# A graph transformer layer: one gather per tile of edges into a ring, and a copy to each item's slot

## What was changed

GpSimd gathers each tile of edges once, 1,564 gathers with one of padding, into `tkv`, a ring of 16 tiles. SyncE then copies the ring's rows to each item's part of `kvr` (now 3 slots of a group) with a transfer from SBUF to SBUF. SyncE reads from a small record per group which ring slots the four items use and how many gathers must have been issued; a gather waits for the landing of the gather four before it, and for every second gather GpSimd reads how many groups must have used the ring's slot. One attribute transfer of four whole tiles serves a group, and since two items may share a tile, TensorE makes four products of 128 columns, each with the block of `we4` that the record names. All loops of the stage are written out instead of turning. The first stage makes the new records and no longer gathers the sources per item. `val` has 13 buffers instead of 16, `onehot` 15.

```diff
+KNOWN = 4
+VR = LAG + 1
+HR = LAG + 3
+TR = 16
+KR = 3
+AR = 3
+ATTR_AHEAD = 2
...
             @block.gpsimd
...
-                for c in range(NC):
-                    at = bass.IndirectOffsetOnAxis(ap=ti[:, c:c + 1], axis=0)
-                    G.indirect_dma_start(out=si_i[:, c, :], out_offset=None, in_=src_dram, in_offset=at).then_inc(si_in, 16)
...
+        tkv = sb("tkv", [P, TR, 2 * D])
+        kvr = sb("kvr", [P, KR, GI, 2 * D])
+        araw = sb("araw", [P, AR, GI, A])
...
+        def numbers(engine, waiter, n, lo, hi, least, most):
+
+            j, g = n // GB, n % GB
+            waiter.wait_ge(rec_in[j % BR], 16 * (j // BR + 1))
             return nc.values_load_multi_w_load_instructions(
-                brow[0:1, bass.ds(GI * n, GI)], engines=[engine], min_val=0, max_val=NB - 1,
...
+                rec[0:1, j % BR, g, lo:hi], engines=[engine], min_val=least, max_val=most,
...
         @block.sync
...
-                wait(sp, at_ps, n - SLOTS + 1)
-                blocks = blocks_of(EngineType.SP, n)
...
-                    sp.dma_start(araw[:, s % SLOTS, i, :], table[bass.ds(tile * P, P), :]).then_inc(attr_in[s % SLOTS], 16)
...
+            def load_attr(n):
...
+                wait(sp, at_ps, n - AR + 1)
+                first = numbers(EngineType.SP, sp, n, 0, 1, 0, NB - 1)[0]
...
+                sp.dma_start(araw[:, n % AR, :, :], table[bass.ds(tile * P, GI * P), :].rearrange("(i p) a -> p i a", i=GI)
+                             ).then_inc(attr_in[n % AR], 16)
+
+            def copy_rows(n):
+
+                wait(sp, alpha_done, n - KR + 1)
+                slots = numbers(EngineType.SP, sp, n, 2 * GI, 3 * GI, 0, TR - 1)
+                need = nc.sync.value_load(rec[0:1, n // GB % BR, n % GB, GI:GI + 1], min_val=KNOWN + 1, max_val=NTG + KNOWN + GI)
+                sp.wait_ge(issued, need)
                 for i in range(GI):
...
+                    sp.dma_start(kvr[:, n % KR, i, :], tkv[:, bass.ds(slots[i], 1), :].rearrange("p a f -> p (a f)")).then_inc(kv_in[n % KR], 16)
...
+            for n in range(NG):
+                j, s = n // GB, n % GB
+                load_attr(n + ATTR_AHEAD)
+                copy_rows(n)
...
         @block.gpsimd
...
-                batch = ((erec_in[jj], 16 * (turn + 1)),) if s % GB == 0 else ()
-                wait_apart(pool, setup, (alpha_done, n - SLOTS + 1), *batch)
-                for i in range(GI):
-                    t = GI * (s % GB) + i
-                    nc.gpsimd.indirect_dma_start(
-                        out=kvr[:, s % SLOTS, i, :], out_offset=None, in_=kv_dram,
-                        in_offset=bass.IndirectOffsetOnAxis(ap=erec[:, jj, t:t + 1], axis=0)).then_inc(kv_in[s % SLOTS], 16)
...
+            def landed(t):
+                pool.wait_ge(tile_in[t % TR], 16 * (t // TR + 1))
+
+            for t in range(NTG):
+                j, u = t // BI, t % BI
...
+                if t % 2 == 0 and t + 1 >= TR:
+
+                    gone = t + 1 - TR
+                    groups = nc.gpsimd.value_load(free[0:1, gone // BI % SR, gone % BI:gone % BI + 1], min_val=1, max_val=NG)
+                if t >= KNOWN:
+                    landed(t - KNOWN)
+                if groups is not None:
+                    pool.wait_ge(k_done, groups)
+                nc.gpsimd.indirect_dma_start(
+                    out=tkv[:, t % TR, :], out_offset=None, in_=kv_dram,
+                    in_offset=bass.IndirectOffsetOnAxis(ap=sidx[:, j % SR, u:u + 1], axis=0), engine_sem=issued).then_inc(tile_in[t % TR], 16)
...
         @block.tensor
...
+                tiles = numbers(EngineType.PE, pe, n, GI + 1, 2 * GI, 0, GI - 1)
                 pe.wait_ge(at_sb, n + 1)
                 wait(pe, v_done, n)
-                T.matmul(p_e[:], at[:], we4[:].rearrange("a i c -> a (i c)"), start=True, stop=True).then_inc(e_ps, 1)
...
+                T.matmul(p_e[:, 0:D], at[:], we4[:, 0, :], start=True, stop=True)
+                for i in range(1, GI):
+                    last = T.matmul(p_e[:, i * D:(i + 1) * D], at[:], we4[:, bass.ds(tiles[i - 1], 1), :].rearrange("a i c -> a (i c)"),
+                                    start=True, stop=True)
+                last.then_inc(e_ps, 1)
```

More of the change, by code:

```diff
@@ L39 @@
 NG = NI // GI
-SLOTS = 4
-RING = 2 * GB
 LAG = GB + GB // 2
+NTG = NT + 1
+NTB = -(-NTG // BI)
+KNOWN = 4
[5 more added lines that the diff above has]
+ATTR_AHEAD = 2
+SR = 7
+BR = 5
+RW = 12
 PAD = 1 << 14
@@ L137, in index_and_nodes @@
         cpx = sb("cpx", [NC, 2, 4, H, CW])
-        bti = sb("bti", [NC, P], I32)
+        tmin = sb("tmin", [P, NC], I32)
+        slot = sb("slot", [P, NC], I32)
+        slotf = sb("slotf", [P, NC])
+        lastb = sb("lastb", [P, NC], I32)
+        lasti = sb("lasti", [P, NC], I32)
+        lastg = sb("lastg", [P, NC], I32)
+        freef = sb("freef", [P, NC])
+        rect = sb("rect", [NC, P // GI, RW], I32)
+        tile0 = sb("tile0", [NC, P // GI])
+        freet = sb("freet", [NC, P], I32)
         cap = sb("cap", [1, 1])
-        erec = sb("erec", [P, NC, 4, 2 * BI], I32)
+        srct = sb("srct", [P, NC, P], I32)
+        ndlt = sb("ndlt", [P, NC, P])
         PARTS = ((0, 2), (2, 4), (4, CB))
@@ L174, in index_and_nodes @@
             MID = 4
-            TR = -(-NC // 4)
+            TQ = -(-NC // 4)
             @block.sync
@@ L372, in _ @@
                 V.tensor_copy(ti[:], tf[:]).then_inc(ti_ready, 1)
+                link(V.tensor_scalar(tmin[:], tf[:], float(NTG - 1), None, ALU.min))
+                link(V.tensor_scalar(slot[:], tmin[:], TR - 1, None, ALU.bitwise_and))
+                V.tensor_copy(slotf[:], slot[:]).then_inc(fields, 1)
+                link(V.tensor_scalar(lastb[:], dt_i[:, :, P - 1], 7, None, ALU.arith_shift_right))
+                link(V.tensor_tensor(lasti[:], lastb[:], iint[:], ALU.add))
+                link(V.tensor_scalar(lastg[:], lasti[:], 2, None, ALU.arith_shift_right))
+                V.tensor_scalar(freef[:], lastg[:], 1.0, None, ALU.add).then_inc(fields, 1)
                 for m in range(CB, AHEAD):
@@ L479, in _ @@
                 for which in range(2):
-                    for m in range(TR):
+                    for m in range(TQ):
                         w = min(4, NC - 4 * m)
[L482 to L485, removed]
+                        act.wait_ge(tr_ps, which * TQ + m + 1)
+                        pv = p_tr[(which * TQ + m) % 2][:, 0:w * P].rearrange("e (c t) -> e c t", c=w)
+                        to = (ndlt if which else srct)[:, 4 * m:4 * m + w, :]
+                        S.activation(to, pv, ACT.Copy).then_inc(tr_sb, 1)
                 with act.Fori(MID, PAIRS - 1) as turn:
@@ L524, in _ @@
                 for which, table in ((0, si), (1, ndl[:])):
-                    for m in range(TR):
-                        bank = which * TR + m
+                    for m in range(TQ):
+                        bank = which * TQ + m
                         wait(pe, tr_sb, bank - 1)
@@ L530, in _ @@
                         last.then_inc(tr_ps, 1)
-                T.transpose(p_i[0:NC, 0:P], bf[:], ident[:]).then_inc(small_ps, 1)
+                pe.wait_ge(fields, 2)
+                for f, field in enumerate((bf, tf, slotf, freef)):
+                    last = T.transpose(p_r[0:NC, f, :], field[:], ident[:])
+                last.then_inc(small_ps, 1)
                 pe.wait_ge(cp_ready, 2)
                 for d in range(2):
-                    pe.wait_ge(small_sb, 1 + d)
+                    wait(pe, small_sb, d)
                     T.transpose(p_i[0:NC, P * (1 + d):P * (2 + d)], cp[:, d, :], ident[:]).then_inc(small_ps, 1)
@@ L578, in edges @@
         one = sb("one", [1, 1])
+        idle = sb("idle", [1, KNOWN + GI])
         cpr = sb("cpr", [1, 2, 2, H * CW])
@@ L609, in edges, with blocks_of, behind, draining @@
         block = ctx.enter_context(nc.Block())
-        def blocks_of(engine, n):
+        def numbers(engine, waiter, n, lo, hi, least, most):
+            j, g = n // GB, n % GB
+            waiter.wait_ge(rec_in[j % BR], 16 * (j // BR + 1))
             return nc.values_load_multi_w_load_instructions(
-                brow[0:1, bass.ds(GI * n, GI)], engines=[engine], min_val=0, max_val=NB - 1,
[L615 to L630, removed]
+                rec[0:1, j % BR, g, lo:hi], engines=[engine], min_val=least, max_val=most,
+                skip_runtime_bounds_check_because="made by the first stage within these bounds")[1]
+        def blocks_of(engine, waiter, n):
+            return numbers(engine, waiter, n, 0, GI, 0, NB - 1)
+        def behind(n):
+            j = n // GB - 1
+            return j if 0 <= j < NBATCH else None
+        def draining(n):
+            return n >= NG
+        def sum_bank(n, i):
+            banks = (p_e, p_qd) if draining(n) and n % 2 == 1 else p_ag
             return banks[i // 2][:, (i % 2) * 256:(i % 2) * 256 + H * CW]
@@ L641, in copy_tail, with load_items, load_record, load_sources @@
```

(269 more changed lines are left out.)

199 lines of the change are left out of this document (91 added, 108 removed).

## What the kernel has to compute

```python
h = relu(layernorm(x))
q, k, v = (h @ Wq + bq), (h @ Wk + bk), (h @ Wv + bv)      # each (12500, 4 heads, 32)
e  = (edge_attr @ We).reshape(-1, 4, 32)
kj, vj = k[src] + e, v[src] + e                            # one row per edge
alpha = einsum('ehc,ehc->eh', q[dst], kj) / sqrt(32)
ex = exp(alpha - segment_max(alpha, dst)[dst])
alpha = ex / (segment_sum(ex, dst)[dst] + 1e-16)
out = segment_sum(vj * alpha[:, :, None], dst).reshape(12500, 128) + (h @ Wskip + bskip)
return x + out + gelu(gelu(out @ W1 + b1) @ W2 + b2)
```

## Baseline

| | us |
|---|---|
| median of 3 runs | 2400.79 (2398.26 to 2402.34) |
| span of the profiled execution | 2405.1 |
| busy in the span: TensorE / VectorE / ScalarE / GpSimd | 1883.3 / 1896.5 / 1641.6 / 1708.3 |
| first gather of the edge stage, last gather starts | 159.5, 2280.2 |
| DMA engines' busy share, 157 to 2,290 us | 0.47 |

### One profiled run, no edit

The page is one execution under the profiler, slowest core; times in us unless marked ns, Lnnn a source line. Parts: engine busy times, 40 slices in busy tenths (PEclk is TensorE's granted clock), DMA queues, the critical chain, the costliest instruction groups (busy, mean ns, idle before and its releaser), DMA issues. The chain is left out here.

```text
span 2405.1 us, 59954 instructions
## 1 busy us (share of the span) xinstructions
PE 1883.3 (78%) x11541; PEld 1311.3 (55%) x11542; DVE 1896.5 (79%) x4847; ACT 1641.6 (68%) x5236; POOL 1708.3 (71%) x1755
## 2 busy tenths in 40 slices
PE   6777777877787778777777888787878777877869
PEld 2334555655565555555555555565556555555544
DVE  7767877887787878778877887788878787877866
ACT  4455776776677677767666776677667667776736
POOL 5327777777777777777777777777777777777714
PEclk9898999999999999999999999999999999999979
DMA  8866444444444444444444444444444444444428
GB/s 238 236 176 183 123 117 121 118 120 119 121 118 120 118 121 117 119 118 119 119 119 122 119 121 118 121 119 119 117 122 118 118 119 121 119 117 119 111 79 244
DMA packets 425639, 312.84 MB, mean 130 GB/s; under 512 B 280975, under 2 KB 370556, under 8 KB 425078
## 3 DMA queue, kind: packets, MB, share of 16 engines
q0 software_dynamic: 81984, 225.10, 32.8%
q1 hardware_dynamic: 343350, 85.12, 16.0%
HBM read 279.20 MB, written 34.48 MB: 130 GB/s over the span
## 5 line engine op out<-in xcount | busy, mean ns | idle before, releaser
L713 POOL DMA_INDIRECT kvr<-kv_rows,erec x1664 | 1614.4, 970 | 507.8 <-issue 494.7
L1009 PE MATMUL p_e<-we,at 128*128 128x512 f32 x832 | 483.3, 664 | 416.5 <-DVE val L844 413.2
L839 DVE TENSOR_TENSOR kvr<-kvr,p_e 128x512 f32<-128x512 f32 x416 | 283.9, 683 | 381.2 <-DMA kvr<-kv_rows,erec 248.1
L1020 PEld LDWEIGHTS p_qd<-qt,st 128*128 128x128 f32 x3328 | 428.7, 200 | 244.0 <-issue 243.3
L904 ACT ACTIVATE onehot<-iota_f,erec 128x128 f32<-128x128 f32 x1664 | 526.4, 389 | 8.6 <-DMA erec<-item_edges 8.6
L1020 PE MATMUL p_qd<-qt,st 128*128 x3328 | 489.1, 292 | 0.0
L1043 PE MATMUL p_ag<-wv,onehot 128*128 128x132 f32 x3280 | 462.7, 283 | 26.1 <-DVE acc L741 16.3
L741 DVE TENSOR_TENSOR acc<-acc,p_ag 128x132 f32 x1640 | 457.6, 279 | 32.2 <-PE p_ag L1043 22.3
L1043 PEld LDWEIGHTS p_ag<-wv,onehot 128*128 128x128 f32 x3280 | 416.3, 195 | 38.5 <-DVE acc L741 26.4
L933 ACT ACTIVATE wv<-val,ex 128x33 f32<-128x33 f32 x1664 | 394.7, 313 | 8.9 <-issue 8.9
L1009 PEld LDWEIGHTS p_e<-we,at 128*128 128x128 f32 x832 | 128.5, 194 | 497.0 <-issue 403.1
(11 more groups left out here) (147 smaller groups left out, 1297.4 us busy)
## 6 DMA issues: line engine op xcount, KB each, us to landing
kvr<-kv_rows,erec POOLq DMA_INDIRECT x1664
araw<-in_edge_attr_dram SPq DMA_DIRECT2D x1536, 16.0 KB
kv_rows<-nodes SPq DMA_DIRECT2D x13, 896.0 KB, 4.4
skip<-skip_rows SPq DMA_DIRECT2D x24, 256.0 KB, 3.4
x<-in_x_dram SPq DMA_DIRECT2D x24, 256.0 KB, 3.7
out_dram<-res SPq DMA_DIRECT2D x24, 256.0 KB, 2.7
skip_rows<-nodes SPq DMA_DIRECT2D x13, 448.0 KB, 5.7
xs<-in_x_dram SPq DMA_DIRECT2D x29, 128.0 KB, 3.4
```

The source lines that it names most:

```text
L713: nc.gpsimd.indirect_dma_start(out=kvr[:, s % SLOTS, i, :], out_offset=None, in_=kv_dram, in_offset=bass.IndirectOffsetOnAxis(ap=erec[:, j ...
L839: V.tensor_tensor(kpart, kpart, pe_, ALU.add).then_inc(k_done, 1)
L1009: T.matmul(p_e[:], at[:], we4[:].rearrange("a i c -> a (i c)"), start=True, stop=True).then_inc(e_ps, 1)
L1020: last = T.matmul(p_qd[:, i * P:(i + 1) * P], st[:, i, :], qt[:, bass.ds(blocks[i], 1), :].rearrange("p a d -> p (a d)"), start=True, stop ...
```

## Forecast, written ahead of the run

GpSimd's gathers were taken to bound the edge stage: 2,401 us, less 127 for 100 fewer gathers, plus 30 for filling and ring stalls, gives 2,304; predicted 2,305 us, range 2,245 to 2,520.

## On the chip

Change in run time: +8.5%.

The kernel after takes 2,604.45 us (median of four runs, 2,598.26 to 2,611.08) against 2,400.56 us: a ratio of 1.085 with a 95% interval of 1.083 to 1.087, about 204 us slower. The profiled execution has a span of 2,596.5 us. The edge stage now runs from about 157 to 2,480 us, 190 us longer; the output stage keeps its length.

What follows compares the result with a forecast made beforehand.

Steps and rivals of the forecast that it cites:

- a way of about three steps: Edge stage, before the first group and after each gather: landing known four gathers later, then the copy; some 10 us.
- 20 us for stalls of the ring: Edge stage: an allowance of 20 us added to the forecast time for stalls of the ring of 16 gathered tiles.
- Fewer gathers: GpSimd in the edge stage: 1,564 gathers for 1,664, so 127 us less on the engine taken as limiting.
- The strongest way to slower: Edge stage: slots come back after 24 us, a gather takes 1.5 us, kernel about 2,640 us; slower had chance 0.35.
- the 0.85 that was foreseen: DMA queues in the edge stage: copying 218 MB again raises their busy share from some 47% to some 85%, lengthening landings.
- TensorE's register reads: TensorE before its products: more reads than today's 0.58 us a group for block numbers, for which it has room.

## Looking back

### Why the prediction was wrong

The kernel took 2,604 us, 85 us above the upper end of the predicted range (2,245 to 2,520 us), and slower where a gain of about 96 us was forecast.

**The main cause: SyncE became the limiting engine.** It now makes four copies per group of four items, with the register reads that say from which ring slots and after which gather. Its instructions run one after the other and came to 5.55 us a group with 0.08 us of waiting, where it had 1.87 us of waiting in 5.1 us before. Without that waiting it is 5.47 us, and 416 groups of it are 2,276 us of the edge stage's 2,323 us. With two more register reads a group on SyncE and not one more transfer the kernel took 3,046 us; with the group's attribute transfer issued by ScalarE in place of SyncE it took 2,325 us, though the copied rows then landed no sooner (3.03 us after their issue for 2.79). Where SyncE hardly waited, the change of its own work times 416 groups comes near the change of the time: 453 us for the two reads (442 measured), 133 us for one longer read of five numbers (123), 50 us less for copies of half the bytes (69 less).

**The step that failed.** The prediction gave the stage to GpSimd and counted SyncE's copies only as a way of about three steps, some 10 us of filling at the start; that they take SyncE's time in every group was not in the sum. Its 20 us for stalls of the ring became 332 us of GpSimd's idle time beyond its own issue (778.5 less 446.7 us), since the slots came free at SyncE's pace. An engine that issues transfers does not show in the busy shares, and its waits were not looked at. The page before would have warned but not given the size: an attribute transfer took SyncE 0.34 us to issue, a read of four numbers 0.30 us. With one transfer and two reads a group more at these prices and the old work of 3.25 us SyncE would have come to about 4.4 us (an estimate, with 0.2 us for each transfer's register work and pauses). A copy of 128 rows from the ring took 0.53 us to issue, 0.19 us more.

**Fewer gathers: right, and worth about what was said.** The prediction took 127 us off for 100 gathers. With the attributes issued by ScalarE, GpSimd's gathers took 1,509.7 us and 453.0 us of their own issue, 1.255 us each: 146 us less than before for all of them. The kernel came to 2,325 us, 81 us below the kernel before. The rest went mostly to GpSimd's other idle time, waits for the ring's slots and for landings, which grew from 13 to 74 us. The predicted 2,305 us is nearly the time of that kernel. Whether GpSimd alone limits it was not settled: GpSimd is in gathers or their issue for 96% of the stage there, but SyncE waits only 0.36 us a group, and making SyncE's read longer cost 84 us.

**The strongest way to slower: a good number from a wrong reason.** It said that a busier DMA would bring ring slots back late, so that a gather takes 1.5 us and the kernel 2,640 us. Gathers did come every 1.47 us, and GpSimd did wait for the slots (312 us). Landings did lengthen too, from 1.8 us after the end of a gather before the change to 2.3 us after it (medians, 300 to 2,100 us), but half a microsecond is little in a round of 16 gathers. The slots were late because the copies were issued late. Letting a tile be known one gather earlier changed the time by 0.3%, and halving the copies' bytes, which brought the DMA engines from 0.72 to 0.61 busy, gave 2.6%, most of it by shorter register reads on SyncE. The 0.72 is less than the 0.85 that was foreseen, as the longer stage spreads the same bytes; with the attributes on ScalarE, when the stage was 2,048 us long, it was 0.81.

**TensorE's register reads: right for this kernel.** It was to have room for them. They grew from 0.33 to 1.29 us a group, yet TensorE waited 423 us for VectorE ahead of the edge products. With the attributes on ScalarE that wait was 35 us, so little of the room was left once SyncE was spared.

The Trainium skill, in "DMA: Bandwidth & Descriptors", section "Issuing engines are not separate DMA queues", says that issuing from several engines saves only the sequencer's time to start a transfer, "which is usually small relative to the DMA itself". The first half agrees with this case: with the attributes on ScalarE's queue the same bytes moved and the copied rows landed no sooner. The second holds for a single copy, 0.53 us to issue and 2.8 us more until its rows had landed, but it misleads for a run of them: landings overlap and one engine's issues do not. Five issues and three reads a group were the limit, and sparing SyncE one issue and one read a group took 279 us off.

### What to carry to other kernels

When work is moved to an engine that only issues transfers, add up its instructions for one round, register reads and pauses too, and compare that with the round's time: busy shares do not show it, but its own waits do, and an engine that no longer waits is the limit. A wait that the profile puts down to a transfer can be the issuer's lateness; see whether the issuer had waited before it issued. Spread issues over the queues of engines that have room before the new scheme is judged, since a gain on one engine may be hidden by the next.

### What the runs showed of the hardware

Of register reads by SyncE, one number took 0.27 us right behind another read, four numbers 0.31 us in the median, and five that begin 28 bytes into a record 1.08 us. The Trainium skill has a floor of about 600 ns for such a load ("DMA: Bandwidth & Descriptors", section "Latency and other measured facts"); the reads of one and of four numbers here lie under it. The place alone does not explain the long ones: TensorE's read of three numbers took 0.77 us in the median where they begin 20 bytes into the record and 0.78 us where they begin 16 bytes into it, and its read of four from the record's start 0.36 us. Whether five would be cheap at another place was not tried.

The first read after the copies was slower: one number took 0.444 us in the mean there, and 0.349 us with copies of half the bytes. The DMA engines' busy share does not set this by itself. With the two added reads it was 0.60 and that read still took 0.43 us; with the copies of half the bytes it was 0.61.

The issue of a copy of 128 rows took SyncE 0.53 us with 1 KB a row and 0.52 us with 512 B, while one transfer of four attribute tiles, 512 rows of 128 B, took 0.40 us. So neither the bytes nor the number of rows alone set the time of an issue; what does was not tried.
